# Two more tables by one-hot lookup, quarter-table one-hots, and row gathers in groups that wait for their landings

**Profiler page.** How to read it: one execution, slowest core, us unless ns; L and a number is a source line. 1 busy time by engine, 2 the same in 40 slices (tenths; PEclk the granted TensorE clock), 3 DMA queues, 4 the chain that set the end, 5 groups by cost and what they waited for, 6 DMA issues and landing times.

```text
span 681.0 us, 6395 instructions
## 1 busy us (share of the span) xinstructions
PE 496.9 (73%) x2504; PEld 396.0 (58%) x2504; DVE 255.9 (38%) x272; ACT 227.3 (33%) x538; POOL 276.6 (41%) x295
## 2 busy tenths in 40 slices
PE   5648644577989956547898993466798995689768
PEld 4425444567856636536775773365675664688655
DVE  5737503233537322214264630331454732343020
ACT  2212313263242414244223242334424241454442
POOL 6774757656100366566500065765610027400000
PEclk7876966866989988669896995785899999779888
DMA  9511511111000111111100011111100002100000
GB/s 213 136 50 32 158 46 52 47 47 48 14 1 0 27 50 44 44 46 49 40 1 0 1 46 47 47 50 47 48 15 1 0 20 54 40 1 1 0 1 0
DMA packets 17292, 26.64 MB, mean 39 GB/s; under 512 B 8377, under 2 KB 10945, under 8 KB 17264
## 3 DMA queue, kind: packets, MB, share of 16 engines
q0 software_dynamic: 9216, 18.89, 10.5%
q1 hardware_dynamic: 8032, 7.34, 4.2%
q10 hardware_dynamic: 16, 0.01, 0.0%
HBM read 26.22 MB, written 0.01 MB: 39 GB/s over the span
## 4 chain that ended last, share of the span: by engine, by line
PE 56%; another core or an unknown queue 21%; ACT 11%; DVE 6%; issue 4%; DMA 0%; POOL 0%; ACTq 0%; POOLq 0%; DVEq 0%
PE ring L356 17%; PE gram L388 17%; PE ring L425 7%; ACT xt L503 4%; PE ring L422 4%; DVE onehot L587 4%; PE ring L434 4%; PE ring L372 3%; ACT pairs L521 3%; PE idb L343 2%; ACT xt L489 2%; PE ring L411 1%; ACT A L510 1%; ACT h L531 1%
## 5 line engine op out<-in xcount | busy, mean ns | idle before, releaser
L306 POOL DMA_INDIRECT rows<-in_tbl,ids_all x288 | 275.8, 958 | 316.4 <-PE ring L372 196.8
L388 PE MATMUL gram<-xt 128*128 128x104 f32 x1024 | 157.6, 318 | 88.5 <-ACT xt L503 34.8
L388 PEld LDWEIGHTS gram<-xt 128*128 128x128 f32 x1024 | 151.3, 233 | 95.4 <-ACT xt L503 36.5
L587 DVE TENSOR_TENSOR onehot<-idb,vrow 125x2048 fp32r<-125x2048 f32 x64 | 144.5, 2288 | 114.3 <-PE idb L343 77.5
L356 PE MATMUL ring<-onehot,table_hi 125*128 125x512 f32 x256 | 117.9, 461 | 31.0 <-issue 14.7
L602 DVE COPY A<-gram 32x208 f32<-32x208 f32 x64 | 32.1, 502 | 279.4 <-PE gram L388 149.6
L356 PE MATMUL ring<-onehot,table_lo 125*128 125x512 f32 x256 | 109.6, 428 | 0.0
L489 ACT COPY xt<-ring 128x512 f32<-128x512 f32 x32 | 33.5, 1047 | 174.3 <-PE ring L356 94.8
L356 PEld LDWEIGHTS ring<-onehot,table_hi 125*128 125x128 f32 x256 | 53.1, 207 | 58.3 <-issue 31.7
L503 ACT COPY xt<-ring 128x256 f32<-128x256 f32 (+1 forms) x144 | 76.7, 664 | 30.2 <-remote 21.0
L510 ACT COPY A<-gram 32x208 f32<-32x208 f32 x64 | 32.3, 508 | 130.7 <-remote 70.1
(11 more groups left out here) (38 smaller groups left out, 205.2 us busy)
## 6 DMA issues: line engine op xcount, KB each, us to landing
rows<-in_tbl,ids_all POOLq DMA_INDIRECT x288
w<-in_tbl SPq DMA_DIRECT2D x3, 448.0 KB
dense<-in_r_dense_features SPq DMA_DIRECT2D x16, 64.0 KB
w<-in_W_top SPq DMA_DIRECT2D x4, 256.0 KB
h<-in_tbl SPq DMA_DIRECT2D x2, 448.0 KB
A<-in_tbl SPq DMA_DIRECT2D x2, 448.0 KB
w<-in_W_top SPq DMA_DIRECT2D x1, 512.0 KB
rows<-in_tbl SPq DMA_DIRECT2D x1, 448.0 KB
```

What stands on the lines that cost most here:

```text
L306: pool.indirect_dma_start(rows[:, i % ROWS, :], None, aps[f"tbl_{f}"], bass.IndirectOffsetOnAxis(ap=ids_all[:, k, f:f + 1].bitcast(U32), a ...
L388: last = pe.matmul(gram[:, s % 2, g // PER_BANK, col:col + QUAD * NA], four, XT[:, s0:s0 + QUAD, 0:NA], start=True, stop=True)
L587: dve.tensor_tensor(onehot[:, c], idb[0:VP].unsqueeze(1).to_broadcast([VP, KC, RS]), vrow[:, c * KC:(c + 1) * KC].unsqueeze(2).to_broadcas ...
```

**Timings so far.**

| | before |
|---|---|
| time, median of 3 runs (lowest, highest) | 687.41 us (680.44, 687.93) |
| the profiled execution: time, span | 682.86 us, 681.0 us |
| mean granted TensorE clock | 0.835 of full speed |
| busy: TensorE, VectorE, ScalarE, GpSimd | 496.9, 255.9, 227.3, 276.6 us |
| gathers: count, mean on GpSimd | 288, 958 ns |
| DMA queue of the gathers | 18.89 MB, 10.5% of 16 engines |

**Computes.**

```python
# ids [2048, 26]; tables of 1000, 1250, 12500 or 125000 rows x 128, fp32
e = jnp.stack([tbl_f[ids[:, f]] for f in range(26)], axis=1)         # 26 lookups a sample
combined = jnp.concatenate([dense[:, None, :], e], axis=1)           # [2048, 27, 128]
inter = jnp.einsum('bfd,bgd->bfg', combined, combined)               # products of all pairs
z = jnp.concatenate([dense, inter[:, triu_i, triu_j], dense], axis=1)  # 351 pairs
h = jnp.maximum(z @ W_top1 + b_top1, 0.0)    # 607 -> 512
h = jnp.maximum(h @ W_top2 + b_top2, 0.0)    # 512 -> 256
y = h @ W_top3                               # 256 -> 1
```

**Modification.**

- Tables 23 and 25 are looked up as well: ten lookups a round instead of eight, 16 gathers a tile instead of 18.
- One-hots are made a quarter of a table at a time, into two slots: half the buffer, twice the handovers.
- The ring of rows shrinks from 45 to 32 slots, two tiles.
- Before the gathers with number 0, 6 and 11 of a tile GpSimd waits until all gathers before them have landed.
- The first tile's rows are transposed in pieces, after lookups 4, 7, 8 and 9; the layers are spread over ten lookups.

```diff
-LOOKUP_TABLES = [2, 5, 10, 12, 13, 14, 15, 19]
-ROWS = 45
+LOOKUP_TABLES = [2, 5, 10, 12, 13, 14, 15, 19, 23, 25]
+ROWS = 32
+GROUPS = (0, 6, 11)
...
-    CH = 2
+    CH = 4
+    SLOTS = 2
...
+            for m in range(NL):
+                yield "lookup", r, m, 0
+                if m == 4:
+                    yield from rows(r, 0, 0)
+                elif m >= 7:
+                    yield from rows(r, 0, *[(1,), (2,), (3, 4)][m - 7])
...
-        onehot = sb("onehot", [VP, CH, KC, RS], F32R)
+        onehot = sb("onehot", [VP, SLOTS, KC, RS], F32R)
...
-                    if i == 2 * NG:
+                    if i == NG:
 
                         pool.wait_ge(lo_ready, NRAW)
+                    if i and g in GROUPS:
+
+                        q, n = (k, g) if g else (k - 1, NG)
+                        pool.wait_ge(rows_landed[q % 3], 16 * (q // 3 * NG + n))
                     pool.indirect_dma_start(
...
-                            last = pe.matmul(ps, part[:, m, c * KC + k, :], onehot[:, c, k, :],
+                            last = pe.matmul(ps, part[:, m, c * KC + k, :], onehot[:, c % SLOTS, k, :],
...
-                    last.then_inc(first_chunk_used if c == 0 else ring_filled, 1)
+                    last.then_inc(chunk_used if c < CH - 1 else ring_filled, 1)
...
-                    if u:
-
-                        if c == 0:
-                            dve.wait_ge(first_chunk_used, u)
-                        else:
-                            dve.wait_ge(ring_filled, filled("lookup", (u - 1) // NL, (u - 1) % NL, 0))
-                    dve.tensor_tensor(onehot[:, c], idb[0:VP].unsqueeze(1).to_broadcast([VP, KC, RS]),
+                    v, d = divmod(u * CH + c - SLOTS, CH)
+                    if v >= 0 and d < CH - 1:
+                        dve.wait_ge(chunk_used, v * (CH - 1) + d + 1)
+                    elif v >= 0:
+                        dve.wait_ge(ring_filled, filled("lookup", v // NL, v % NL, 0))
+                    dve.tensor_tensor(onehot[:, c % SLOTS], idb[0:VP].unsqueeze(1).to_broadcast([VP, KC, RS]),
...
+                if stage == "lookup":
+                    one_hot(r, a, 2, 3)
                 if stage == "lookup" and a + 1 < NL:
                     if r == 0:
                         lower_part(a + 1)
-                    one_hot(r, a + 1)
+                    one_hot(r, a + 1, 0, 1)
```

More of the change, by code:

```diff
@@ L63, in build @@
     WARM_UP = 16
-    assert (NL, NX, TSTEPS, H1 // P, H2 // P) == (8, 5, 4, 4, 2)
+    assert (NL, NX, TSTEPS, H1 // P, H2 // P) == (10, 5, 4, 4, 2)
     def stages():
@@ L78, in stages @@
             A, B = 2 * r - 2, 2 * r - 1
[L79 to L100, removed]
+            for m in range(NL):
[4 more added lines that the diff above has]
+                    yield from rows(r, 0, *[(1,), (2,), (3, 4)][m - 7])
+                if r == 0:
+                    continue
+                if m in (0, 1):
+                    yield from layer("layer2", A, m)
+                if m == 2:
+                    yield from layer("layer3", A, 0)
+                if m == 3:
+                    yield from layer("unblock", B, *range(NU))
+                if m == 4:
+                    yield from layer("pairs", B, *range(len(K_PAIR)))
+                if m in (5, 6, 7):
+                    yield from layer("layer1", B, *[(0,), (1, 2), (3,)][m - 5])
+                if m in (8, 9):
+                    yield from layer("layer2", B, m - 8)
             if r:
@@ L160, in build @@
         ids_all = sb("ids_all", [P, NTILE, NTAB], I32)
-        ids_round_i = sb("ids_round_i", [NTAB, RS], I32)
         ids_round = sb("ids_round", [NTAB, RS], F32R)
@@ L172, in build @@
         A = sb("A", [P, NA, NI])
-        pairs = sb("pairs", [NI, QUAD, PAIRS])
+        pairs_and_ids = sb("pairs_and_ids", [NI + NTAB, QUAD, PAIRS])
+        pairs = pairs_and_ids[0:NI]
+        ids_round_i = pairs_and_ids[NI:].rearrange("p j x -> p (j x)")[:, 0:RS].bitcast(I32)
         x = sb("x", [P, KX, HALF])
@@ L187, in build @@
         h1_flat, w1_flat, w2_flat = (t[:].rearrange("p k s -> p (k s)") for t in (h1, w1, w2))
-        assert ROWS - 2 * NG >= KT
-        late_rows = rows[:, 2 * NG:2 * NG + KT, :].rearrange("p k d -> p (k d)")
-        raw_places = [h1_flat[:, 0:W], early_a[:, 0:W], w1_flat[:, 0:W], w1_flat[:, W:2 * W], w2_flat[:, 0:W], late_rows]
+        assert ROWS - NG >= 2 * KT
+        late_rows = rows[:, NG:NG + 2 * KT, :].rearrange("p k d -> p (k d)")
+        raw_places = [h1_flat[:, 0:W], early_a[:, 0:W], w1_flat[:, 0:W], w1_flat[:, W:2 * W], w2_flat[:, 0:W],
+                      late_rows[:, 0:W], late_rows[:, W:2 * W]]
         NRAW = len(raw_places)
@@ L215, in build @@
         onehot_ready = sem("onehot_ready")
-        first_chunk_used = sem("first_chunk_used")
+        chunk_used = sem("chunk_used")
         ring_filled = sem("ring_filled")
@@ L249, in load_ids_round @@
                     sp.wait_ge(ids_round_ready, r)
-                sp.dma_start(ids_round_i[:], aps["ids_t"][:, r * RS:(r + 1) * RS]).then_inc(ids_round_landed, 16)
+                sp.dma_start(ids_round_i, aps["ids_t"][:, r * RS:(r + 1) * RS]).then_inc(ids_round_landed, 16)
             def load_raw(m):
@@ L574, in lower_part, with one_hot @@
                 dve.tensor_tensor(table_lo[:, m], raw[m], table_hi[:, m].bitcast(F32), ALU.subtract).then_inc(lo_ready, 1)
-            def one_hot(r, m, chunks=range(CH)):
+            def one_hot(r, m, *chunks):
                 u = r * NL + m
@@ L596, in ids_of_round @@
                     dve.wait_ge(idb_ready, NL * r)
-                dve.tensor_copy(ids_round[:], ids_round_i[:]).then_inc(ids_round_ready, 1)
+                dve.tensor_copy(ids_round[:], ids_round_i).then_inc(ids_round_ready, 1)
             def store_products(r, t, s):
@@ L612, in _ @@
             dve.wait_ge(vrow_ready, 1)
-            one_hot(0, 0)
+            one_hot(0, 0, 0, 1)
             lower_part(0)
             for stage, r, a, n in stages():
+                if stage == "lookup":
+                    one_hot(r, a, 2, 3)
                 if stage == "lookup" and a + 1 < NL:
@@ L629, in _ @@
                     if r + 1 < NB and a >= 2 and n == 1:
-                        one_hot(r + 1, 0, [a - 2])
+                        one_hot(r + 1, 0, a - 2)
 N_WEIGHTS = 7
```

**Effect.** New time over old: 0.9125, so faster.

The changed kernel takes 621.32 us (median of 10 runs, 616.49 to 626.04); the kernel before, timed beside it, 684.22 us (676.02 to 692.77). The ratio is 0.9125, 95% interval 0.9074 to 0.9176: faster by 8.8%. The forecast of 650 us, range 615 to 680, holds the time; the gain came out larger than forecast. The profiled execution has a span of 622.0 us, and a mean granted TensorE clock of 0.918, against 0.835 before.

A forecast was written before the change was run, and what follows sets the result against it. The prediction took late signals, not an engine's work, to bound the kernel. Its sum was 687 - 96 - 5 + 44 + 16 + 5 = 651 us; it predicted 650 us, range 615 to 680.

The forecast's parts named there:

- What bounds the kernel: Chain of waits: 21% of the span, about 146 us, belongs to no engine; TensorE's signals lag while GpSimd issues gathers without pause.
- Why the waits help: GpSimd's gathers: a pause after every 5 or 6, shorter than the stretch that did no harm, lets TensorE's signals through.
- stalls removed by the waits: Waits on the chain that no engine owns: four fifths of some 120 us of stalls go, -96 us.
- one-hots by quarters in two slots: VectorE's handovers to lookups with less buffered: +0.5 us on each of the 32 old lookups, +16 us.
- eight lookups more, transposes less, ring of 32: Eight added lookups, about 5.5 us each, +44 us; dropped gathers and transposes, -5 us at most; TensorE's fourth-tile wait, +5 us.
- The way to a loss: GpSimd's pauses: landings take 8 us each, sixteen tiles 704 us, bounding the kernel at about 715 us; chance of slower 0.07.

**Why the prediction was right, and what it had too small.**

The main cause of the measured outcome: issued one every 1.25 us without a break, GpSimd's gathers held back what TensorE signals to the other engines, and the waits for landings slow the gathers down. With the waits alone added to the old kernel it took 582.81 us, 0.834 of the old kernel beside it; with all of the change but the waits it took 691.62 us, 0.988. The rest of the change, once the waits are there, costs time: the whole of it took 621.32 us and stands at 0.9125.

**What bounds the kernel: right.** The forecast read the 21% of the chain that no engine owned as signals of TensorE that arrive late while GpSimd issues gathers. In the profile after it is 2%, without the waits 13%, with the waits alone 3%. All who wait for TensorE are let go together: ScalarE and VectorE both at 299.42 us, ScalarE, SyncE and GpSimd between 256.87 and 257.23 us. Is the signal late, or the matmul's own end? The Trainium skill, "Perfetto Trace Analysis", section "Tensor Engine Instruction (MATMUL, LD_WEIGHTS)", says that the end of a matmul in the trace is an estimate. The order of work in the trace of the kernel before speaks for the signal:

```profile
246.97 0.47 ACT L531 ACTIVATE h<-ring,b 128x256 f32<-128x256 f32 x1 [6.14 <-PE ring L356]
...
247.50 1.02 PE L443 MATMUL ring<-h,w 128*1 128x256 f32 x4 [1.82 <-issue]
...
248.46 0.33 PE L372 MATMUL ring<-ident,dense 128*128 128x128 f32 x1
...
299.42 0.50 ACT L510 COPY A<-gram 32x208 f32<-32x208 f32 x1 [7.44 <-remote]
299.42 0.49 DVE L602 COPY A<-gram 32x208 f32<-32x208 f32 x1 [8.39 <-remote]
```

The lookup whose last matmul ends at 245.68 us comes ahead of the matmuls at 247.50 (which start 0.06 us after the ScalarE store that they need) and of the transposes at 248.46 us in TensorE's program. TensorE had begun both, and ScalarE still waited for that lookup until 256.87 us. No run was made to separate the two further.

**Why the waits help: half right.** The forecast held that a pause after five or six gathers lets the signals through, because six gathers in a row had done no harm. With no pause at all, and a memset on GpSimd of 0.38 us after each gather as a filler, 53 gathers ran in a row at one every 1.49 us, and the changed kernel took 619.24 us (0.885). With a memset of 0.11 us, which left the pace at 1.25 us, it took 705.44 us (1.014). So the pace counts and the pause is one way to lower it: 16 gathers of the changed kernel take from 102.9 to 128.5 us, 1.6 us each. And a group of six isn't free of stalls: in one, products were stored only 3.9 us after their end.

**The sum, term by term,** in us of a kernel of 687, measured by the ratios:

| term | forecast | measured |
|---|---|---|
| stalls removed by the waits | -96 | -114 (ratio 0.834) |
| one-hots by quarters in two slots | +16 | +14.5 (0.855 less 0.834) |
| eight lookups more, transposes less, ring of 32 | +44 | +39.5 (0.9125 less 0.855) |
| sum | -36 | -60 |

The third row is the least certain. The old kernel took 684.22 us beside the whole change and 699.58 and 698.76 us beside the experiments; by the times, that row is 22 us (621.32 less 599.16), and the second 16.4 us.

The mis-sized term is the first: -96 us forecast, -114 us measured. The forecast put the time that no engine owned at 146 us (21% of the span are 143), took about 25 us of it as loading at the start, and let a fifth of the other 120 remain. But little of that start was loading: the eighth lookup of the first round was stored at 91.73 us in the kernel before, after a wait without a releaser, and at 59.70 us with the waits alone, and up to there the chain has no time without a releaser any more. Its store in the kernel before:

```profile
91.73 1.01 ACT L489 COPY xt<-ring 128x512 f32<-128x512 f32 x1 [12.99 <-remote]
```

and with the waits alone:

```profile
59.70 1.01 ACT L494 COPY xt<-ring 128x512 f32<-128x512 f32 x1 [4.07 <-PE ring L361]
```

Over the whole chain some 143 us became 17 us with the waits alone; new waits for rows, 29.9 us of TensorE's time, took part back. The second term came out near its forecast, in part by luck, as no row stood behind its 0.5 us a lookup. The forecast also left out the clock: with the waits alone TensorE's mean granted clock was 0.894 of full speed, and 0.918 with all of the change, against 0.835 before, and the same 1024 product matmuls took 143 to 144 us instead of 157.6. In the profile after, the clock (the last figure but two) is 0.65 from 100 to 135 us, with gaps in TensorE's work and a wait for rows of 5.2 us, and 1.00 from 200 to 230 us, where TensorE is busy for 28.48 of 30 us: the upper of its two levels, 2.4 GHz.

```profile
100.00:135.00 35.00, 24.60 (x147) 22.79 (x147) 8.88 (x16) 14.22 (x44) 20.73 (x23) 0.65 0.17 46
200.00:230.00 30.00, 28.48 (x109) 19.08 (x110) 17.66 (x16) 7.86 (x12) 4.86 (x6) 1.00 0.04 10
```

**The way to a loss: did not come.** The forecast's strongest way to a slower kernel was slow landings, 8 us a pause. Once the tables were loaded, the pauses mostly took 1.8 to 2.4 us. This agrees with the Trainium skill, "DMA: Bandwidth & Descriptors", section "Anatomy of one DMA — SWDGE (gpsimd) path", which gives a DMA of GpSimd about 2.0 us of fixed time. The longest, while the tables were loading, took 7.2 us. The slower pace does show in the first round, where TensorE waited 10.6 and 5.2 us for the rows of the third and the fourth tile; the forecast had 5 us over the program for such waits.

**What the lookups were for.** Without waits a gather less also meant fewer stalls: the chain's part without a releaser fell from some 143 to 90 us with no waits in the kernel, and that just paid for the added lookups (0.988). Once the gathers are paced, they are nearly hidden behind TensorE (GpSimd and DMA have 4% of the chain after, the lookups 21%), and a lookup is TensorE's own time; the trade turned into a loss with its smaller buffers: 36 us (the changed kernel with the long memset less the old one with the waits, 619.24 and 582.81 us, in one series) to 54 us (0.9125 less 0.834). How much of that is the lookups themselves was not taken apart.

**What to carry to other kernels.**

When the chain gives a large share to nobody, look at what the releases have in common: here 17 of ScalarE's 28 such waits of 2 us or more ended within 3.5 us after the end of a run of gathers, and the other 11 inside one. Then change the pace of that one thing alone, before moving work off it: a fix of a few lines was worth 16.6%, and the larger rebuilding that came with it gave a third to a half of that back. To tell a pace from a pause, put in filler of two lengths, one of which leaves the pace as it was.

**What the runs showed of the hardware.**

- Indirect gathers of 128 rows of 512 bytes that follow one another every 1.25 us delayed what TensorE signals to ScalarE, VectorE, SyncE and GpSimd, by up to some 11 us after the first round (a lookup that ended at 245.68 us was stored at 256.87 us, 3.3 us after the last of 18 gathers). At one every 1.49 us the longest such wait for the products was 2.0 us. Where between the two it begins was not narrowed, and neither was the cause behind it.
- The other direction was not held back where the trace shows it: inside the same run of 18 gathers, ScalarE's store that ended at 247.44 us let TensorE start at 247.50 us.
- The DMA engines were far from full meanwhile: the gathers' queue took 10.5% of them before and 10.3% after, and all queues together 20% inside that run of 18 gathers (232 to 253 us).
